# A two-step graph network on one core: choices of five tiles moved into the first product loop, and part of the first search moved to ScalarE

**Profiler page.** The page is one execution under the profiler, slowest core; times in us unless marked ns, Lnnn a source line. Parts: engine busy times, 40 slices in busy tenths (PEclk is TensorE's granted clock), DMA queues, the critical chain, the costliest instruction groups (busy, mean ns, idle before and its releaser), DMA issues.

```text
span 934.3 us, 10274 instructions
## 1 busy us (share of the span) xinstructions
PE 808.7 (87%) x3647; PEld 645.3 (69%) x3647; DVE 632.5 (68%) x1270; ACT 347.2 (37%) x516; POOL 120.1 (13%) x156
## 2 busy tenths in 40 slices
PE   2756899999888888978988799887898789999997
PEld 1644778887667767856766577666676667877885
DVE  7466999974748777328877666989889777860000
ACT  4654323323121211235786665024555543330000
POOL 2400100000000000000000000002565620002350
PEclk9985899999999998989999899898988999999999
DMA  8911556463420110347444667310113457836772
GB/s 289 307 51 46 213 199 250 170 240 119 153 74 30 46 46 24 104 133 260 160 172 171 209 234 249 126 53 23 47 58 116 153 163 246 298 113 240 261 262 100
DMA packets 72998, 145.00 MB, mean 155 GB/s; under 512 B 6458, under 2 KB 42526, under 8 KB 67680
## 3 DMA queue, kind: packets, MB, share of 16 engines
q1 hardware_dynamic: 72928, 144.18, 44.7%
HBM read 98.04 MB, written 46.13 MB: 154 GB/s over the span
## 4 chain that ended last, share of the span: by engine, by line
PE 46%; DVE 33%; ACT 8%; DMA 5%; issue 5%; DVEq 1%; SPq 0%; POOL 0%; ACTq 0%; POOLq 0%
PE ACC L1997 29%; PE ACC L2015 7%; DVE cand L1569 5%; DVE X L1579 5%; ACT X L1096 5%; DMA part_d<-STG 3%; DVE X L1597 3%; DVE E L1649 2%; PE ACC L1915 2%; PE BIG L1969 2%; PE BIG L1932 2%; PE BIG L1981 2%; DVE PAN L1373 2%; DVE state L1356 1%; DMA STG<-part_d 1%
## 5 line engine op out<-in xcount | busy, mean ns | idle before, releaser
L1997 PE MATMUL ACC<-XA,PAN 128*128 128x512 f32 (+3 forms) x1452 | 352.4, 402 | 17.7 <-DVE STG L1433 5.8
L1997 PEld LDWEIGHTS ACC<-XA,PAN 128*128 128x128 f32 (+3 forms) x1452 | 271.7, 189 | 84.9 <-issue 14.6
L1444 DVE SCALAR_TENSOR_TENSOR X<-E,state 128x1354 bf16<-128x1354 f32 (+1 forms) x69 | 109.4, 1632 | 0.1
L1096 ACT ACTIVATE X<-E,state 128x1354 bf16<-128x1354 f32 (+1 forms) x60 | 84.7, 1415 | 20.1 <-DVE state L1540 20.1
L1997 PE MATMUL ACC<-XB,PAN 128*128 128x512 f32 (+3 forms) x363 | 82.7, 390 | 0.0
L1997 PEld LDWEIGHTS ACC<-XB,PAN 128*128 128x128 f32 (+3 forms) x363 | 66.7, 184 | 15.8
L1010 ACT CAST PAN<-BIG 128x1408 fp32r<-128x1408 f32 x33 | 43.9, 1330 | 70.7 <-PE BIG L1981 70.7
L2202 PE MATMUL ACC<-XB,PAN 128*128 128x512 f32 (+3 forms) x242 | 68.2, 446 | 0.0
L798 POOL TENSOR_TENSOR STG<-STG,AR 128x512 f32<-128x512 f32 x8 | 10.8, 1344 | 413.8 <-DMA STG<-in_x_dram 411.5
L2202 PEld LDWEIGHTS ACC<-XB,PAN 128*128 128x128 f32 (+3 forms) x242 | 52.4, 217 | 13.6
L1024 ACT ACTIVATE STG<-ACC,state 128x512 f32<-128x512 f32 (+1 forms) x22 | 15.1, 688 | 112.4 <-PE ACC L1997 60.3
(11 more groups left out here) (265 smaller groups left out, 1111.8 us busy)
## 6 DMA issues: line engine op xcount, KB each, us to landing
PAN<-panels_d SPq DMA_DIRECT2D x22, 1408.0 KB, 6.3
panels_d<-PAN SPq DMA_DIRECT2D x11, 1408.0 KB, 5.6
E<-panels_d SPq DMA_DIRECT2D x8, 1408.0 KB
AR<-in_adj_dram SPq DMA_DIRECT2D x10, 677.0 KB, 5.9
E<-in_adj_dram SPq DMA_DIRECT2D x10, 640.0 KB
ht_d<-XB SPq DMA_DIRECT2D x22, 256.0 KB, 3.7
XB<-ht_d SPq DMA_DIRECT2D x11, 512.0 KB, 4.5
xat_d<-XB SPq DMA_DIRECT2D x11, 512.0 KB, 3.5
```

What stands on the lines that cost most here:

```text
L1096: last = nc.scalar.activation(X[0:R, N + 8:2 * N + 8].bitcast(BF16)[:, o:o + N], Et(i), f, bias=minus_try[0:R, i:i + 1], accum_out=out_[0: ...
L1444: nc.vector.scalar_tensor_tensor(out=scratch(len(evaluated))[0:R, :], in0=Et(i), scalar=t_try[0:R, i:i + 1], in1=Et(i), op0=ALU.is_gt, op1 ...
L1997: last = nc.tensor.matmul(acc[0:R, :], pan(slot, ph)[0:c, k * P:k * P + R], nat(rhs, rh, k), start=(m == 0), stop=(m == n - 1))
```

**Starting point.**

- device time, median of 3 (lowest to highest): 936.86 us (934.95 to 937.27)
- the profiled execution: time, span: 936.05 us, 934.3 us
- PE / DVE / ACT / POOL busy: 808.7 / 632.5 / 347.2 / 120.1 us
- mean granted TensorE clock: 0.943
- one evaluation on DVE, L1444, mean (x69): 1,632 ns
- one MAX8 of a choice on DVE, L1569, mean (x33): 1,572 ns
- one MATCH_REPLACE8 of a choice, L1579, mean (x33): 1,562 ns
- the masked copy of a choice, L1597, mean (x22): 1,624 ns
- the subtraction of the weights, L1649, mean (x22): 1,590 ns

**Reference program.**

```python
def _adj_from_feats(Xa, W1, W2, W3):
    logits = (Xa @ W1) @ W2 @ (Xa @ W3).T
    # per row: keep the largest entries until their softmax mass
    # reaches 0.9, and take the softmax of what is kept
    ...
R = S / clip(S.sum(axis=1)); Xf = Xa = relu(layernorm(x))
for s in range(2):
    A = _adj_from_feats(Xa, W1, W2, W3)
    Xf = R @ Xf
    Xa = A @ Xa
    Z = Z + (Xf @ U1[s] + Xa @ U2[s])
Y = layernorm(X + Z) * gamma + beta
# a second layer multiplies twice more by matrices made of adj
```

**Change tried.** ScalarE evaluates the last three tiles of the first search, VectorE the other eight, and both searches share one routine. The choices and weights of five tiles (and the choice of a sixth) stand inside the first product loop; `choose` in the first step uses one half of the scratch buffer `X`, as ScalarE writes in the other.

```diff
-ACT_TILES = 5
+ACT_TILES = (3, 5)
...
+        AHEAD = 5
...
         def flag_sum(m):
-            if m < NT:
-                b = (NT + m) % 2
+            if m < AHEAD:
+                b = (NT - AHEAD + m) % 2
+            elif m < NT:
+                b = (NT + m + AHEAD) % 2
...
+            def act_evaluate(s, i):
+                R = rows(i)
+                for f, out_ in ((ACT.Relu, m_try), (ACT.Sign, sign_sum)):
...
+            def first_search(r, k, summed):
+                if k == 0:
+                    act.wait_ge(try_made, r + 1)
+                act.wait_ge(row_summed, summed)
+                act_evaluate(0, NT - ACT_TILES[0] + k)
+                if k == ACT_TILES[0] - 1:
+                    act_round_done()
...
                     row_sum(i + 1)
                     panel_high_part(i + 1)
+                if i == 0:
+                    first_search(0, 0, 2)
+                    first_search(0, 1, 2)
+                if i in (2, 3):
+                    first_search(i - 1, 0, i + 2)
                 if i >= 1:
                     t_high_part(NT + i - 1)
+                if i in (2, 3):
+                    first_search(i - 1, 1, i + 2)
                 act.wait_ge(rR_made, i + 1)
                 product_out(i, rR)
+                if i in (0, 2, 3):
+                    first_search((0, 0, 1, 2)[i], 2, i + 2)
...
-                    for i in range(NT):
+                    for i in range(share):
                         evaluate(i)
                         between(n)
                         n += 1
...
+                    dve.wait_ge(act_evaluated, first + r + 1)
...
-                if i >= 2:
+                if s == 0 and i:
+                    dve.wait_ge(weights_made, i)
+                elif i >= 2:
                     dve.wait_ge(weights_made, NT * s + i - 1)
-                if i == 1 and s == 0:
-                    dve.wait_ge(row_summed, NT)
...
-            PER_STEP = 5
+            STEPS = (3, 7, 13, 17, 22)
             def between0(n):
-                if n % PER_STEP == 0:
-                    rg1_step(n // PER_STEP)
+                if n in STEPS:
+                    rg1_step(STEPS.index(n))
             search0(between0)
-            rg1_step(7)
             choose(0, 0)
-            rg1_step(8)
-            choose(0, 1)
-            rg1_step(9)
-            weigh(0, 0)
-            choose(0, 2)
-            rg1_step(10)
-            weigh(0, 1)
+            rg1_step(len(STEPS))
+            for i in range(AHEAD):
+                rg1_step(len(STEPS) + 1 + i)
+                weigh(0, i)
+                choose(0, i + 1)
...
             for i in range(NT):
-                if i + 2 < NT:
-                    weigh(0, i + 2)
+                if i + AHEAD < NT:
+                    weigh(0, i + AHEAD)
...
-                if i + 3 < NT:
-                    choose(0, i + 3)
+                if i + AHEAD + 1 < NT:
+                    choose(0, i + AHEAD + 1)
...
             def join_flags(m):
                 pe.wait_ge(flags_made, m + 1)
-                if m < NT:
-                    pe.wait_ge(panel_low, NT + m - 1)
+                if AHEAD <= m < NT:
+                    pe.wait_ge(panel_low, NT + m - AHEAD + 1)
...
             def panel_of_adj(i):
                 pe.wait_ge(ones_added, i + 1)
+                if i - 2 >= NT - AHEAD:
+                    pe.wait_ge(weights_made, i - 2 - (NT - AHEAD) + 1)
...
             def panel_of_weights(p):
                 i = p % NT
+                if p < 2 * NT:
+                    pe.wait_ge(weights_made, min(p - NT + AHEAD - 1, NT))
...
                     graph_product(i, i % 2, XA, ACC[0], blocks=(0, NT // 2 + 1))
-                    if i == NT - 2:
-                        join_flags(0)
+                    if i >= NT - AHEAD:
+                        join_flags(i - (NT - AHEAD))
...
-                if i == NT - 2:
-                    join_flags(1)
...
                 if i == 0:
-                    join_flags(2)
+                    join_flags(AHEAD)
                 graph_product(i, (NT + i) % 2, XA, ACC[0]).then_inc(product_made, 1)
-                if i + 3 < NT:
-                    join_flags(i + 3)
+                if i + AHEAD + 1 < NT:
+                    join_flags(i + AHEAD + 1)
```

More of the change, by code:

```diff
@@ L148, in gnn_kernel @@
         half_dinv = t_try
-        minus_try, sign_sum = colsum, nmax
+        minus_try, sign_sum = (rD, colsum), nmax
         reach = m_lo
@@ L250, in ar, with xs @@
             return AR[0:rows(i), (i % 2) * N:(i % 2 + 1) * N]
-        def xs(i, pad=False):
-            o = (i % 2) * (N + 8)
+        def xs(i, pad=False, s=1):
+            o = (i % 2 if s else 0) * (N + 8)
             return X[0:rows(i), o:o + N + (8 if pad else 0)]
@@ L261, in gnn_kernel @@
         RT = 3
+        ROUNDS_OF_0 = 1 + len(AIMS[0])
+        AHEAD = 5
         def row2(i):
@@ L961, in _, with act_round_done @@
                 batch_high_part(b)
+            scratched = [0]
+            def act_evaluate(s, i):
+                R = rows(i)
+                for f, out_ in ((ACT.Relu, m_try), (ACT.Sign, sign_sum)):
+                    scratched[0] += 1
+                    if scratched[0] > 2:
+                        act.wait_ge(act_scratched, scratched[0] - 2)
+                    o = (scratched[0] % 2) * N
+                    last = nc.scalar.activation(X[0:R, N + 8:2 * N + 8].bitcast(BF16)[:, o:o + N], Et(i), f,
+                                                bias=minus_try[s][0:R, i:i + 1], accum_out=out_[0:R, i:i + 1])
+                    last.then_inc(act_scratched, 1)
+            def act_round_done():
+                act.wait_ge(act_scratched, scratched[0])
+                nc.scalar.copy(act_scratch, act_scratch).then_inc(act_evaluated, 1)
+            def first_search(r, k, summed):
[5 more added lines that the diff above has]
+                    act_round_done()
             def exps(s, i):
@@ L996, in row_sum @@
                     act.wait_ge(row_summed, i)
+                if scratched[0]:
+                    act.wait_ge(act_scratched, scratched[0])
                 nc.scalar.activation(X[0:R, N + 8:2 * N + 8], ar(i), ACT.Copy,
@@ L1087, in _ @@
             spread_roots(1)
[L1089 to L1101, removed]
+            share = NT - ACT_TILES[1]
             for r in range(1 + len(AIMS[1])):
-                act.wait_ge(try_made, r + 1)
-                for k in range(ACT_TILES):
+                act.wait_ge(try_made, ROUNDS_OF_0 + r + 1)
+                for k in range(ACT_TILES[1]):
                     for i, n in V_AFTER.items():
@@ L1107, in _ @@
                             v_high_part(i)
-                    act_evaluate(NT - ACT_TILES + k)
-                act.wait_ge(act_scratched, scratched[0])
-                nc.scalar.copy(act_scratch, act_scratch).then_inc(act_evaluated, 1)
+                    act_evaluate(1, NT - ACT_TILES[1] + k)
+                act_round_done()
             dumps = [0]
@@ L1519, in search0, with narrowing @@
                 guess(0)
+                narrowing(0, 0, between)
+            def narrowing(s, first, between):
+                share = NT - ACT_TILES[s]
                 n = 0
-                for r in range(1 + len(AIMS[0])):
+                for r in range(1 + len(AIMS[s])):
                     if r:
-                        interpolate_log(tries[0], AIMS[0][r - 1])
-                    link(nc.vector.tensor_copy(t_try.bitcast(I32), tries[0]))
-                    for i in range(NT):
+                        interpolate_log(tries[s], AIMS[s][r - 1])
+                    link(nc.vector.tensor_copy(t_try.bitcast(I32), tries[s]))
+                    nc.vector.tensor_scalar(minus_try[s], t_try, -1.0, None, ALU.mult).then_inc(try_made, 1)
+                    for i in range(share):
                         evaluate(i)
@@ L1528, in search0 @@
                         n += 1
[L1529 to L1548, removed]
+                    dve.wait_ge(act_evaluated, first + r + 1)
+                    a = slice(share, NT)
                     link(nc.vector.scalar_tensor_tensor(out=sign_sum[:, a], in0=sign_sum[:, a], scalar=float(N),
@@ L1552, in search1 @@
                                                         in1=m_try[:, a], op0=ALU.mult, op1=ALU.add))
-                    narrow_log(tries[1])
+                    narrow_log(tries[s])
                 link(nc.vector.tensor_copy(hi.bitcast(I32), hi))
+            def search1(between):
+                guess(1)
+                narrowing(1, ROUNDS_OF_0, between)
                 link(nc.vector.memset(pairs[:, :], 1.0))
@@ L1564, in freeing, with round_of_eight @@
                 dve.wait_ge(port_free, freed[0])
-            def round_of_eight(i, sync, last=False, frees=False):
+            def round_of_eight(s, i, sync, last=False, frees=False):
                 R = rows(i)
-                sync(nc.vector.max(cand[0:R, :], xs(i)))
+                sync(nc.vector.max(cand[0:R, :], xs(i, s=s)))
```

(16 more changed lines are left out.)

**Outcome.** The edit hardly moved the run time (-0.43%).

The changed kernel takes 932.38 us (median; 927.88 to 936.73 over 14 runs), the kernel before, in the same comparison, 935.8 us (932.27 to 941.52). The ratio is 0.9957, 95% interval 0.9939 to 0.9975: 4.0 us faster, between 2.3 and 5.7.

A forecast was written before the change was run, and what follows sets the result against it. TensorE was taken to pace the first product loop (14.74 us a tile), VectorE the second's early tiles; -8 + 3 + 4 - 5 = -6 us gave 931 us, with 923 to 939 eight times in ten.

The forecast's parts named there:

- The term of -8 us for the second loop: Second product loop: the excess of steps 5 to 8 goes, two tile pairs fall to about 21.5 us, giving 8 us.
- the other steps would keep their wait: Second product loop: the five steps that keep a choice still wait, their flag joined after the product ahead of it.
- The +3 us for later first panels: First loop: eight VectorE evaluations instead of six stand ahead of the transposed low part, costing about 3 us.
- The +4 us for the third round: First loop, third round: ScalarE's tiles and the panel after evaluation 17 may hold TensorE about 4 us.
- The -5 us at the end of the loop: End of the first loop: some 5 us of waits go, as early choices no longer bunch there.
- The way to a slower end: First loop: VectorE slips behind TensorE's 14.74 us in each of the last five steps, two to three us each: 941 us.
- 27 us for three choices and three weights: First loop: VectorE gains three choices and three weights, three passes plus one each, about 27 us of work.

**Why the prediction was right in sign and size, and where its parts were off.**

The forecast was 931 us from a sum of -6 us; measured is 4.0 us less than before (2.3 to 5.7) and a median of 932.38. In the traces its four terms, -8, +3, +4 and -5, measure -8.1, +2.9, +3.2 and -2.7.

**The cause.** The gain is the choices and weights taken out of the second product loop. That loop fell from 146.6 to 138.5 us. With only two tiles weighed ahead and ScalarE's share kept (below: with the choices put back), it took 144.9 us and the kernel 1.0021 of the one before; with the choices moved and all evaluations on VectorE, it took 138.7 us and the kernel 0.9978. Every kernel with five tiles ahead lies at 138.4 to 138.7. Against the kernel with the choices put back, moving them is worth 6.5 us of this loop.

**The term of -8 us for the second loop was right in size (-8.1), in part by luck.** It was placed in two pairs of tiles, 26.36 + 24.70 us down to 21.5 each. These pairs fell to 23.57 and 21.85, which is 5.6 us; 1.4 us came in the pair ahead of them and 1.5 in the last projection. Each of these two is a projection that ran faster (4.62 us before and 3.12 after; 5.42 and 3.91), and with the choices put back they took 3.14 and 3.91 us too, so they are not the choices' doing. Split the other way, 3.6 us are less time without work for TensorE and 4.5 us are the same matmuls run faster, at a mean granted clock of 0.96 instead of 0.94; with the choices put back, busy time was already 1.8 us below that of the kernel before. Nor was the excess of the two pairs all waiting, as the forecast had it: three flag matmuls left the loop, of which two had waited, 1.26 and 2.48 us. Behind the second of these waits a projection took 5.43 us, and it takes 2.88 without the wait; that makes up most of what the second pair gained.

**That the other steps would keep their wait was right.** The order that makes it was not touched: a flag matmul stands behind a product and waits for choice and panel on VectorE. At the five places behind a product where a flag matmul still stands, TensorE waited 9.5 us in all before and 9.1 after.

**The +3 us for later first panels was right, and its cause mostly.** The transposed low part ended 20.4 us after the first evaluation, 17.4 before. With the first two low-part steps moved forward among VectorE's evaluations it ended at 18.0; with ScalarE's third tile out of the way as well, at 17.4. So 2.4 us are VectorE's order, as said, and 0.6 ScalarE's.

**The +4 us for the third round came one round earlier.** TensorE was to wait for the panel behind evaluation 17. It did not. The third U1 product (TensorE's 24 matmuls behind the third tile of the first loop) starts 53.4 us after the first evaluation, 47.3 before; 2.9 us of that were there at the first product, and most of the rest came before the second. What holds TensorE there is VectorE's low part behind evaluation 14. TensorE waited only 0.51 us for it, because the wait of 2.32 us at the first U1 product had left it at the low clock and twelve matmuls took 4.58 us instead of 3.00. But that clock is not the cause: with the choices put back, and VectorE's order in the search the same, the twelve took 2.97 us, TensorE waited 2.11 us for this low part, and the second and third products started 38.1 and 53.4 us after the first evaluation, as in the changed kernel. With all five steps earlier this low part comes sooner, and the second product starts at 34.2. So the mechanism was right and its place was one panel off.

**The -5 us at the end of the loop was too much.** From the third U1 product to the end the loop took 122.4 us before (47.3 to 169.7) and 119.7 after (53.4 to 173.1): -2.7. The waits of 3.7 and 1.4 us are gone. But one of 2.07 us came, and the transposes and matmuls behind it ran at the low clock (eleven transposes 2.55 us instead of 1.37). That clock cost 1.2 us, and this trace alone shows it: in the five variants of the changed kernel that were run, a wait of 2.07 to 2.10 us at the same place was followed by the high clock. And three tiles that gained a flag matmul took 15.0 us each instead of 14.74.

**The way to a slower end did not happen.** VectorE was to slip behind TensorE in the last five steps by two to three us each. TensorE waited for VectorE only at the last of them, the 2.07 us. From 180 to 275 us VectorE itself waited 11.5 us for ScalarE's copies of TensorE's products, 8.1 of it just ahead of the first of these steps. There was nearly room enough even without ScalarE's help: with all eleven tiles evaluated by VectorE the first loop took 174.1 us, 0.9 more, or 2.1 more up to the last low part, where the clock does not yet differ. The forecast's 27 us for three choices and three weights are more than the passes it names (3 x 6.3 = 19 us); against the kernel with the choices put back VectorE was busy 22.4 us longer in this loop and 4.4 longer without work where it reads the flags. No term of the sum rests on it.

**What stays open.** Of the 3.5 us that the first loop grew, 1.2 are the clock at its end. Up to the last low part, just ahead of that, it grew from 162.0 to 164.3 us from the first evaluation. With the choices put back it is 163.5 there, so 0.8 us go with the moved choices and their flags; with all five steps earlier it is 162.9, so 1.4 go with the position of the steps. These are single executions: the kernel with all five steps earlier, at 0.9938 of the one before, is not separated from the changed kernel by the times, and how often the clock falls in a longer series no run here shows.

**What to carry to other kernels.**

Where one engine's pieces are interleaved with another's loop, moving one piece earlier gains nothing if the next one keeps its place: with two steps moved, TensorE gained 2.4 us at one tile and lost 4.4 at the next; only with all five moved did the loop get shorter, by 1.4 us beside the clock. Move optional work out of the loop whose wait it ends (here 6.5 us of that loop), and check by a run whether the work handed to a third engine to make room was needed: here it gave 1 to 2 us in the traces, which the times do not separate from nothing. Before a low clock is called a cost, see what TensorE waits for next: here, behind twelve matmuls at the low clock, it waited 0.51 us for VectorE, behind the same twelve at the high clock 2.11, and the next product started at the same time. With differences of half a per cent, compare stages between fixed marks and leave the spans alone: the same unchanged code took 513.9 to 520.0 us in seven traces.

**What the runs showed of the hardware.**

A short wait can leave TensorE at the low clock. In windows of the kernel after, just behind the waits of 2.32 and 2.07 us (stretch, length, PE busy, granted clock, DMA share, GB/s), and of the run with all five steps earlier, around its wait of 1.50 us (with all engines):

```profile
120.20:122.50 2.30, 2.27 (x6) 0.56 1.05 436
...
264.40:267.00 2.60, 2.60 (x14) 0.50 0.49 202
```

```profile
116.00:121.00 5.00, 3.50 (x16) 2.59 (x15) 4.97 (x6) 0.69 (x1) 0.46 (x1) 1.00 0.59 243
```

The granted clock behind the first two is at or near half of full speed, the 1.2 GHz level; behind the wait of 1.50 us it stayed at 2.4 GHz. Waits of one length went both ways: twelve matmuls took 4.58 us behind the wait of 2.32 us and 2.97 behind one of 2.35 in the kernel with two tiles weighed ahead; 4.58 behind a wait of 1.51 us with the first two low-part steps earlier and 2.99 behind the one of 1.50 with all five earlier. The same wait thus costs or does not cost the clock from one execution to the next. The Trainium skill ("TensorE: Matmul & The Clock Gate", Part 1) says that the gate passes half or all of the pulses by how busy the engine has lately been, and that the number of slow matmuls at a kernel's start varies between runs of one kernel. The trace agrees on the two levels, with windows at 0.50 and 1.00; that runs differ is seen here in mid-kernel, with twelve matmuls at 4.58 or 2.97 us.
